# Two attention layers and a mixture of experts on one core: a rotation in three pieces, and expert blocks rolled into each other

## The chip, the core and the metric

The kernel runs on one core of a Trainium2 chip. Its engines are TensorE (PE in the profile; PEld is its weight load), VectorE (DVE), ScalarE (ACT), GpSimd (POOL) and SyncE (SP), which issues the DMAs. The metric is the device time of one execution in microseconds.

## What is computed

Cut to what matters (B, S, H = 4, 512, 256; 2048 tokens):

```python
def attn(x):                       # first layer: 16 query heads, 4 key/value heads of 128
    h = rmsnorm(x) * ln_weight
    q, k, v = h @ Wq.T + bq, h @ Wk.T + bk, h @ Wv.T + bv
    q, k = rope(q), rope(k)        # t * cos + concat(-t2, t1) * sin
    p = softmax(mask(q @ k.T / sqrt(128)))
    return (p @ v) @ Wo.T

def ffn(x):                        # 32 query heads, 8 key/value heads of 64, no rope; then experts
    h = x + attention(rmsnorm(x, ln1_w))
    t = rmsnorm(h, ln2_w)
    w, e = top2(softmax(t @ gate_w))            # 8 experts
    up = relu(t @ w1[e]) * (t @ w3[e])          # 256 -> 1024
    return h + sum over the two e of w * (up @ w2[e])

x = x + layernorm(attn(layernorm(x)))
x = x + layernorm(ffn(layernorm(x)))
```

## The kernel before

All engines run programs written by hand, joined by semaphores. Most products are made in three matmuls of a high and a low part (`hi*hi + hi*lo + lo*hi`). ScalarE makes the high part by a copy, VectorE or GpSimd the low part by a subtraction.

**Attention.** The work is 32 steps: 16 of the first layer (4 batches x 4 groups of heads), then 16 of the second. A step of the first layer has 16 units, one for each of 4 heads and 4 tiles of 128 queries, and each unit is a slot. In slot n TensorE does the scores of unit n (`scores`, L762, and the mask, L768) and turns the probabilities of unit n-6 (`turn`, L776). VectorE takes the maximum of unit n (L1160), inverts the row sum of unit n-2 (L1166) and scales its probabilities (L1172). ScalarE takes the exponential of unit n (L985) and copies turned probabilities (L996). The tables `OWN` and `NORM_...` say in which slot of a step other work stands; `EVENTS` collects them. For the first layer: the key tile of the next step is projected in slot 4 (`project`, L727 to L729), query tiles 0, 1 and 2 of the next step in slots 6, 8 and 14, tile 3 of the step itself in slot 0, v in slot 2 and turned in slot 6 (`turn_v`, L748); value products (`values`, L786) stand in slots 3, 7, 11 and 15, and the two output projections of the step before (`output`, L806 to L808) in slots 10 and 12. Once in four steps normalised rows of the next batch are turned in slots 9 and 13 (`turn_rows`, L739).

Value products, turned v and turned rows share one PSUM bank, `o_bank`. A value product is copied by ScalarE (`oT_hi`, L942) and its low part made by VectorE (`oT_lo`, L1177), one slot after the product; then the bank is free. `values`, `turn_v` and `turn_rows` wait for that, and `output` waits for the last `oT_lo` of its step. Projections and outputs alternate between two other banks.

A query or key projection of the first layer is copied with its bias by ScalarE (`projected`, L962, two buffers). GpSimd multiplies it by the cosines (`times_cos`, L593); VectorE rotates (`rotate`): two halves times sines (L1145, L1147) and the sum (L1154, into `qT` or `kT`). All three stand in VectorE's slot after the projection's, behind the scaling and the `oT_lo` of that slot.

**Experts.** Tokens are sorted into 23 blocks of 256 slots, each of one expert. For a block and each of 8 tiles of 128 hidden columns, `up` is 12 matmuls (L881 to L883), then relu on ScalarE (L1076), the product on VectorE (`gated`, L1349), its high part on ScalarE (`gated_hi`, L1081) and low part on VectorE (`gated_lo`, L1354), then `down`, 6 matmuls (L895 to L899) into a bank of the block. `down` lags `up` by three tiles, so a block is `up` 0 to 7 with `down` 0 to 4 between them, then `down` 5, 6, 7; before `down` 4 the next block's tokens are turned (`turn_block`, L865). The next block's tokens (`take_block`: `slot_hi` L1058, `slot_lo` L1330) and weights (`split_high` L1067 and L1068, `split_low` L1338 and L687, `w2_lo` L697) are split behind tile 4: the weight tiles of block j+1 in passes f = 4 to 11 of block j's loop on ScalarE and VectorE, which runs to `FT + SPLIT_LAG` = 12, so the last four follow the block's own work. SyncE loads the weights of block j when those of block j-2 are split, then that block's tokens, and then stores the result of block j-2 (`next_block`). A loop holds two blocks, as buffers alternate; the 23rd stands alone.

Of the kernel before, what the change touches and what calls it, by code (L numbers as in the profile page):

```python
# [5 lines left out]
F32 = mybir.dt.float32  # L6
# [8 lines left out]
P = 128  # L15
# [32 lines left out]
SPLIT_LAG = 4  # L48
N_GATED = 4
# [97 lines left out]
def splits_at(n):  # L147

    late = [(which, of + 1) for kind, which, of in EVENTS.get(n - 3, []) if kind == "project" and which == T_K]
    soon = [(which, of + 1) for kind, which, of in EVENTS.get(n - 1, []) if kind == "project" and which != T_K]  # L150
    return [(which, of) for which, of in late + soon if of < STEPS]

# [36 lines left out]
def program(nc, x_in, cos_in, sin_in, wa_in, ba_in, oa_in,  # L189
            wb_in, ob_in, ln_in, gate_in, w1_in, w2_in, w3_in, out):  # L190
    with ExitStack() as ctx:
# [524 lines left out]
        def _(pe):  # L716
# [152 lines left out]
            def expert_block(j, par, last=False):  # L869
                def up(f):  # L870
                    dst = up_bank[f % N_UP]
                    cols = slice(f * P, (f + 1) * P)
                    pe.wait_ge(product_ready, FT * j + f + 1)
                    if f in POOL_LOW:
                        pe.wait_ge(w13_pool_ready, FT * j + low_count(f, POOL_LOW))
                    else:
                        pe.wait_ge(w13_ready, FT * j + low_count(f, DVE_LOW))
                    for n in range(2):
                        half = dst[:, n * SLOTS:(n + 1) * SLOTS]
                        for k in range(KT):  # L880
                            pe.matmul(half, w13_hi[:, n, k, cols], slot_hi[:, par, k, :], start=(k == 0), stop=False)  # L881
                            pe.matmul(half, w13_hi[:, n, k, cols], slot_lo[:, par, k, :], start=False, stop=False)  # L882
                            mm = pe.matmul(half, w13_lo[:, n, k, cols], slot_hi[:, par, k, :],  # L883
                                           start=False, stop=(k == KT - 1))
                    mm.then_inc(up_ready, 1)

                def down(f):
                    if f == 0:
                        pe.wait_ge(result_ready, j + 1)
                    pe.wait_ge(w2_ready, FT * j + f + 1)  # L890
                    pe.wait_ge(gated_ready, FT * j + f + 1)
                    i = f % N_GATED
                    for a in range(SA):
                        half, rows = down_bank[par][:, a * H:(a + 1) * H], slice(a * P, (a + 1) * P)
                        pe.matmul(half, gated_hi[:, i, rows], w2_hi[:, f, :], start=(f == 0 and a == 0), stop=False,  # L895
                                  skip_group_check=True)
                        pe.matmul(half, gated_hi[:, i, rows], w2_lo[:, f, :], start=False, stop=False,
                                  skip_group_check=True)
                        mm = pe.matmul(half, gated_lo[:, i, rows], w2_hi[:, f, :], start=False, stop=(f == FT - 1),  # L899
                                       skip_group_check=True)  # L900
                    mm.then_inc(down_done, 1)
# [11 lines left out]
            with pe.Fori(0, BLOCKS // 2) as pair:  # L913
                for par in range(2):
                    expert_block(2 * pair + par, par)
            expert_block(BLOCKS - 1, 0, True)

        @block.scalar
        def _(act):
# [152 lines left out]
            def expert_block(j, par, last=False):  # L1072
                for f in range(FT + SPLIT_LAG):
                    if f < FT:
                        act.wait_ge(up_ready, FT * j + f + 1)
                        act.activation(rectified[:, f % N_UP, :], up_bank[f % N_UP][:, 0:SLOTS], ACT.Relu)\  # L1076
                            .then_inc(relu_ready, 1)
                    if 1 <= f <= FT:
                        g = f - 1
                        act.wait_ge(product_ready, PRODUCT0 + FT * j + g + 1)  # L1080
                        act.activation(gated_hi[:, g % N_GATED, :], gated[:, g % N_GATED, :], ACT.Copy)\  # L1081
                            .then_inc(gated_high_ready, 1)
                    if f == FT and not last:
# [4 lines left out]
            for f in range(FT):  # L1088
                split_high(0, 0, f)
            take_block(0, 0)  # L1090
            with act.Fori(0, BLOCKS // 2) as pair:
                for par in range(2):
                    expert_block(2 * pair + par, par)
            expert_block(BLOCKS - 1, 0, True)
# [4 lines left out]
        def _(dve):  # L1099
# [41 lines left out]
            def rotate(step, t):  # L1141
                n = turn_number(step, t)
                i = n % 2
                dve.wait_ge(*emptied(X_NUMBER["project", t, step]))
                dve.tensor_tensor(times_sin[0:D1 // 2, i, :], projected[D1 // 2:D1, i, :],  # L1145
                                  sinT[D1 // 2:D1, :], ALU.mult)
                dve.tensor_tensor(times_sin[D1 // 2:D1, i, :], projected[0:D1 // 2, i, :],  # L1147
                                  sinT[0:D1 // 2, :], ALU.mult).then_inc(sin_ready, 1)
                dve.wait_ge(sin_ready, n + 1)
                dve.wait_ge(cos_ready, n + 1)  # L1150
                if t < T_K and step:
                    dve.wait_ge(scores_ready, start_of(step - 1) + (t + 1) * GROUP[0])
                dst = qT[:, t, :] if t < T_K else kT[:, step % 2, :]
                dve.tensor_tensor(dst, times_cos[:, i, :], times_sin[:, i, :], ALU.add)\  # L1154
                    .then_inc(q_ready if t < T_K else k_ready, 1)
# [44 lines left out]
            for t in FIRST_TILES:  # L1200
                rotate(0, t)
            for n in range(LAST_SLOT):
# [140 lines left out]
            def expert_block(j, par, last=False):  # L1343
                for f in range(FT + SPLIT_LAG):
                    i, g = f % N_GATED, f - 1
                    if f < FT:
                        dve.wait_ge(relu_ready, FT * j + f + 1)
                        dve.wait_ge(down_done, DOWN0 - N_GATED + FT * j + f + 1)
                        dve.tensor_tensor(gated[:, i, :], up_bank[f % N_UP][:, SLOTS:2 * SLOTS],  # L1349
# [97 lines left out]
```

## Time and profile before

| | |
|---|---|
| three runs, us | 2118.68 median (2111.32 to 2121.69) |
| profiled execution, us | 2119.49, of which span 2117.6 |
| mean granted TensorE clock | 0.954 of 2.4 GHz |
| busy, share of the span | PE 87%, PEld 69%, DVE 74%, ACT 61%, POOL 58% |
| chain that ended last | PE 64%, DVE 15%, ACT 8%, issue 7%, POOL 6% |
| stages, us from the start | start 0 to 44, first attention layer to 694, second to 1536, routing and sorting to 1629, experts to 2056, combining to the end at 2118 |

An engine's busy time counts its instructions, not its waits. The chain follows the work that ended last back from the end, at each step to what released it. A granted clock of 1.00 is TensorE at 2.4 GHz, 0.50 at 1.2 GHz; a value between is a stretch with both. In an order of time, "[0.43 <-DVE gated_lo L1354]" is idle time of the engine ahead of the instruction, and what ended it.

### The profile page before, as it was taken

How to read it: one execution, taken by the hardware profiler on the slowest of the kernel's cores; microseconds unless marked ns; L12 is line 12 of the kernel's file. 1: busy time of each engine (PE TensorE's matmuls, PEld its weight loads, DVE VectorE, ACT ScalarE, POOL GpSimd, SP SyncE). 2: the span in 40 equal slices, each digit the busy share in tenths (PEclk: the TensorE clock that was granted, in tenths of full speed). 3: DMA queues.
4: the chain of work that ended last, by engine and by line, in shares of the span. 5: the costliest groups of instructions: out<-in, count | busy, mean ns of one | idle time of the engine just before them, and what ended most of it. 6: DMA issues, size and time to landing. Idle time of an engine off the chain costs nothing.

```text
span 2117.6 us, 38294 instructions
## 1 busy us (share of the span) xinstructions
PE 1850.3 (87%) x12142; PEld 1470.9 (69%) x12142; DVE 1563.4 (74%) x3685; ACT 1300.5 (61%) x3728; POOL 1231.4 (58%) x1299
## 2 busy tenths in 40 slices
PE   5899899989998999999999999999832999999980
PEld 3666676667766767666766666776632999999980
DVE  6888878887887688778778887778551777777756
ACT  3556555655655677777777777777512667666650
POOL 5534533543454887678767876676016655565645
PEclk9999999999999999999999999999955999999995
DMA  5001100110001100000000000000015455555523
GB/s 219 26 26 35 42 26 26 35 41 26 26 26 41 36 26 26 26 26 26 26 26 26 26 26 26 26 26 11 11 53 213 151 203 208 208 193 188 188 78 111
DMA packets 83269, 147.38 MB, mean 70 GB/s; under 512 B 4656, under 2 KB 60464, under 8 KB 82736
## 3 DMA queue, kind: packets, MB, share of 16 engines
q1 hardware_dynamic: 80048, 137.14, 19.1%
q0 software_dynamic: 3072, 8.39, 1.2%
q8 instruction: 77, 1.26, 0.3%
q14 instruction: 72, 0.59, 0.1%
HBM read 127.16 MB, written 18.35 MB: 69 GB/s over the span
## 4 chain that ended last, share of the span: by engine, by line
PE 64%; DVE 15%; ACT 8%; issue 7%; POOL 6%; DMA 0%; ACTq 0%; POOLq 0%; DVEq 0%
PE bank L766 7%; PE bank L776 7%; PE bank L791 7%; PE bank L881 4%; PE bank L883 4%; PE bank L882 4%; PE bank L806 3%; PE bank L807 3%; PE bank L808 3%; PE bank L786 3%; DVE times_sin L1147 2%; PE bank L727 2%; PE bank L728 2%; PE bank L729 2%; PE bank L762 2%
## 5 line engine op out<-in xcount | busy, mean ns | idle before, releaser
L985 ACT ACTIVATE probs<-bank,negmax 128x128 f32<-128x128 f32 (+3 forms) x768 | 413.6, 539 | 289.1 <-DVE negmax L1160 286.8
L1172 DVE TENSOR_SCALAR probs<-probs,rinv 128x128 f32<-128x128 f32 (+3 forms) x768 | 458.6, 597 | 0.1
L996 ACT ACTIVATE probsT<-bank 128x128 f32<-128x128 f32 (+3 forms) x768 | 341.6, 445 | 172.0 <-PE bank L776 170.3
L1160 DVE TENSOR_REDUCE negmax<-bank 128x1 f32<-128x128 f32 (+3 forms) x768 | 363.3, 473 | 102.8 <-PE bank L768 101.3
L776 PE MATMUL bank<-identity,probs 128*128 128x128 f32 x1920 | 342.5, 277 | 23.5 <-ACT probsT L996 14.9
L593 POOL TENSOR_TENSOR times_cos<-projected,cosT 128x512 f32<-128x512 f32 x80 | 121.0, 1513 | 275.9 <-ACT projected L962 275.9
L776 PEld LDWEIGHTS bank<-identity,probs 128*128 128x128 f32 x1920 | 207.4, 141 | 77.3 <-issue 40.2
L881 PE MATMUL bank<-slot_hi,w_hi 128*128 128x256 f32 x736 | 211.1, 287 | 2.0 <-DVE slot_lo L1330 2.0
L883 PE MATMUL bank<-slot_hi,w_lo 128*128 128x256 f32 x736 | 209.3, 284 | 0.0
L882 PE MATMUL bank<-slot_lo,w_hi 128*128 128x256 f32 x736 | 209.3, 284 | 0.0
L579 POOL TENSOR_TENSOR w_lo<-w_qkv,w_hi 128x256 fp32r<-128x256 f32 x192 | 167.3, 871 | 58.2 <-ACT w_hi L930 47.8
L762 PE MATMUL bank<-kT,qT 128*128 128x128 f32 (+3 forms) x512 | 186.2, 446 | 9.8 <-ACT probs L985 7.2
L626 POOL TENSOR_TENSOR q_hl<-projected,ones 64x512 fp32r<-64x512 f32 x128 | 135.1, 1056 | 96.9 <-issue 85.9
L1177 DVE TENSOR_TENSOR oT_lo<-bank,oT_hi 128x512 fp32r<-128x512 f32 x128 | 88.1, 688 | 134.9 <-ACT oT_hi L942 134.9
L806 PE MATMUL bank<-wo_hi,oT_hi 128*128 128x256 f32 x512 | 155.9, 305 | 27.7 <-issue 26.0
L768 PE MATMUL bank<-causal_b,identity_b 128*128 128x128 bf16 x768 | 174.1, 227 | 0.0
L631 POOL TENSOR_TENSOR q_hl<-projected,q_hl 64x512 fp32r<-64x512 f32 x128 | 167.2, 1306 | 8.8
L727 PE MATMUL bank<-hT_hi,w_hi 128*128 128x512 f32 x384 | 168.2, 438 | 1.6 <-DVE hT_lo L1136 1.6
L985 ACT ACTIVATION_READ_ACCUMULATOR probs<-bank,negmax 128x1 f32 x768 | 162.7, 212 | 0.0
L791 PE MATMUL bank<-probsT,v 128*64 128x512 f32 (+3 forms) x1024 | 153.6, 443 | 1.3 <-ACT probsT L996 1.3
L728 PE MATMUL bank<-hT_lo,w_hi 128*128 128x512 f32 x384 | 152.9, 398 | 0.0
L729 PE MATMUL bank<-hT_hi,w_lo 128*128 128x512 f32 x384 | 152.3, 397 | 0.0
(184 smaller groups left out, 5167.1 us busy)
## 6 DMA issues: line engine op xcount, KB each, us to landing
w_even<-w_in_dram SPq DMA_DIRECT2D x36, 1024.0 KB, 7.1
w_odd<-w_in_dram SPq DMA_DIRECT2D x33, 1024.0 KB, 7.1
w_qkv<-wa_in_dram SPq DMA_DIRECT2D x16, 768.0 KB, 4.4
w_qkv<-wb_in_dram SPq DMA_DIRECT2D x16, 768.0 KB, 4.4
w_o<-oa_in_dram SPq DMA_DIRECT2D x16, 512.0 KB, 3.7
w_o<-ob_in_dram SPq DMA_DIRECT2D x16, 512.0 KB, 3.8
slot_tok<-slot_rows SPq DMA_DIRECT2D x23, 256.0 KB, 9.6
slot_results<-result SPq DMA_DIRECT2D x23, 256.0 KB, 2.2
```

What stands on the lines that cost most here:

```text
L727: pe.matmul(x_bank[:, :], w_hi[:, k, cols], hT_hi[:, slot, k, :], start=(k == 0), stop=False)
L762: pe.matmul(dst[:, 0:w], qT[:, h, q * P:w], kT[:, step % 2, 0:w], start=True, stop=False)
L776: mm = pe.transpose(turn_bank[unit % N_TURN][:, k * P:(k + 1) * P], probs[:, unit % N_PROB, k * P:(k + 1) * P], identity[:, :])
L791: mm = pe.matmul(o_bank[i * D2:(i + 1) * D2, k * P:S], v[:, step % 2, k, kv * D2:(kv + 1) * D2], probsT[:, j % 2, i, k, k * P:S], start=(k ...
L806: pe.matmul(half, oT_hi[:, j, rows], wo_hi[:, j, :], start=(j == 0), stop=False)
L881: pe.matmul(half, w13_hi[:, n, k, cols], slot_hi[:, par, k, :], start=(k == 0), stop=False)
L882: pe.matmul(half, w13_hi[:, n, k, cols], slot_lo[:, par, k, :], start=False, stop=False)
L883: mm = pe.matmul(half, w13_lo[:, n, k, cols], slot_hi[:, par, k, :], start=False, stop=(k == KT - 1))
L985: act.activation(probs[:, i, 0:w], score_bank[unit % N_SCORE][:, 0:w], ACT.Exp, bias=negmax[:, i:i + 1], accum_out=rowsum[:, i:i + 1]).the ...
L996: act.activation(probsT[:, j % 2, i, 0:q + 1, q * P:(q + 1) * P], turn_bank[unit % N_TURN][:, 0:(q + 1) * P].rearrange("p (k n) -> p k n", ...
L1160: dve.tensor_reduce(negmax[:, i:i + 1], score_bank[unit % N_SCORE][:, 0:(Q_ORDER[unit % QT] + 1) * P], AX_X, ALU.max, negate=True).then_in ...
L1172: dve.tensor_scalar(probs[:, i, 0:w], probs[:, i, 0:w], rinv[:, i:i + 1], None, ALU.mult)\
```

## The change

Two parts, independent of each other.

First, `rotate` takes one of three pieces, and a projection in slot n has its pieces in slots n+1, n+2 and n+3 on VectorE, an older projection's piece first. They stand behind `oT_lo` of the slot. The pieces' order of `sin_ready` is counted by `rotated_until`.

Second, the blocks are rolled into each other. The loops over tiles run to 8 only. `down` 5, 6 and 7 of block j-1 stand behind `up` 0, 1 and 2 of block j; `gated_hi` and `gated_lo` of tile 7 stand in the next block's pass 0, the copy of the result in its pass 3; the weight tiles 4 to 7 of a block are split in its own passes 0 to 3, tiles 0 to 3 in passes 4 to 7 of the block before. The next block's tokens are turned behind `up` 5 and split in pass 6. The first block and the last two stand outside the loop of pairs.

```diff
+TURN_AT, TAKE_AT = 5, 6
+PIECES = 3
+def rotations_at(n):
+    return [(which, of, piece) for piece in reversed(range(PIECES))
+            for kind, which, of in EVENTS.get(n - 1 - piece, [])
+            if kind == "project" and which != T_V and layer(of) == 0]
...
 # TensorE
+            def expert_block(j, par, first=False, last=False):
                 pe.wait_ge(block_T_ready, j + 1)
-                for f in range(FT + DOWN_LAG):
-                    if f < FT:
-                        up(f)
-                    if f == FT - 1 and not last:
+                for f in range(FT):
+                    up(j, par, f)
+                    if f == TURN_AT and not last:
                         turn_block(j + 1, 1 - par)
                     if f >= DOWN_LAG:
-                        down(f - DOWN_LAG)
+                        down(j, par, f - DOWN_LAG)
+                    elif not first:
+                        down(j - 1, 1 - par, f - DOWN_LAG + FT)
...
 # ScalarE
+                    if f:
+                        high(j, f - 1)
+                    elif not first:
+                        high(j - 1, FT - 1)
+                    if f == TAKE_AT and not last:
                         take_block(j + 1, 1 - par)
-                    if f >= SPLIT_LAG and not last:
+                    if f < FT - SPLIT_LAG:
+                        split_high(j, par, f + SPLIT_LAG)
+                    elif not last:
                         split_high(j + 1, 1 - par, f - SPLIT_LAG)
...
 # VectorE
-            def rotate(step, t):
+            def rotate(step, t, piece):
...
+                if piece == 0:
+                    dve.wait_ge(*emptied(X_NUMBER["project", t, step]))
+                    dve.tensor_tensor(times_sin[0:D1 // 2, i, :], projected[D1 // 2:D1, i, :],
+                                      sinT[D1 // 2:D1, :], ALU.mult).then_inc(sin_ready, 1)
+                elif piece == 1:
+                    dve.tensor_tensor(times_sin[D1 // 2:D1, i, :], projected[0:D1 // 2, i, :],
+                                      sinT[0:D1 // 2, :], ALU.mult).then_inc(sin_ready, 1)
+                else:
+                    dve.wait_ge(sin_ready, rotated_until(step, t))
+                    dve.wait_ge(cos_ready, n + 1)
...
+                    dve.tensor_tensor(dst, times_cos[:, i, :], times_sin[:, i, :], ALU.add)\
+                        .then_inc(q_ready if t < T_K else k_ready, 1)
...
-                    if kind == "project" and which != T_V and layer(of) == 0:
-                        rotate(of, which)
+                for which, of, piece in rotations_at(n):
+                    rotate(of, which, piece)
...
+                    if f:
+                        low(j, f - 1)
+                    elif stored_before is not None:
+                        low(j - 1, FT - 1)
+                    if f == DOWN_LAG and stored_before is not None:
+                        take_result(j - 1, 1 - par, stored_before)
+                    if f == TAKE_AT and not last:
+                        take_block(j + 1, 1 - par)
+                    if f + SPLIT_LAG in DVE_LOW:
+                        split_low(j, par, f + SPLIT_LAG)
+                    elif f - SPLIT_LAG in DVE_LOW and not last:
+                        split_low(j + 1, 1 - par, f - SPLIT_LAG)
```

VectorE's order in a step of the first layer, slots 7 and 8, as it was (`rinv`, `negmax`, `probs` are the inversion, maximum and scaling of a slot; `times_sin` and `qT` the rotation of query tile 0):

```order
L1166 RECIPROCAL rinv<-rowsum 128x1
L1160 TENSOR_REDUCE negmax<-bank 128x1
L1172 TENSOR_SCALAR probs<-probs,rinv 128x256
L1145 TENSOR_TENSOR times_sin<-projected,sinT 64x512
L1147 TENSOR_TENSOR times_sin<-projected,sinT 64x512
L1154 TENSOR_TENSOR qT<-times_cos,times_sin 128x512
L1166 RECIPROCAL rinv<-rowsum 128x1
L1160 TENSOR_REDUCE negmax<-bank 128x1
L1172 TENSOR_SCALAR probs<-probs,rinv 128x512
L1177 TENSOR_TENSOR oT_lo<-bank,oT_hi 128x512
```

The same two slots on VectorE in the changed kernel:

```order
L1204 RECIPROCAL rinv<-rowsum 128x1
L1198 TENSOR_REDUCE negmax<-bank 128x1
L1210 TENSOR_SCALAR probs<-probs,rinv 128x256
L1192 TENSOR_TENSOR kT<-times_cos,times_sin 128x512
L1181 TENSOR_TENSOR times_sin<-projected,sinT 64x512
L1204 RECIPROCAL rinv<-rowsum 128x1
L1198 TENSOR_REDUCE negmax<-bank 128x1
L1210 TENSOR_SCALAR probs<-probs,rinv 128x512
L1215 TENSOR_TENSOR oT_lo<-bank,oT_hi 128x512
L1184 TENSOR_TENSOR times_sin<-projected,sinT 64x512
```

The key tile's sum has come into slot 7, and of tile 0's rotation only the first instruction is still ahead of `oT_lo`.

VectorE at the end of an expert block as it was, from the low part of tile 7 (`gated_lo`) to the next block's first product (`slot_lo` is the next block's tokens, `w_lo` weight tiles 5 and 7 of the next block; the register instructions set up waits):

```order
L1338 TENSOR_TENSOR w_lo<-w_odd,w_hi 128x4x128
L1354 TENSOR_TENSOR gated_lo<-gated,gated_hi 128x256
L1328 REGISTER_ALU
L1330 SCALAR_TENSOR_TENSOR slot_lo<-bank,ln_w,slot_hi 128x256 x2
L1337 REGISTER_ALU
L1338 TENSOR_TENSOR w_lo<-w_odd,w_hi 128x4x128
L1337 REGISTER_ALU
L1338 TENSOR_TENSOR w_lo<-w_odd,w_hi 128x4x128
L1361 ISA
L1362 COPY result<-bank 128x512
L1348 REGISTER_ALU
L1349 TENSOR_TENSOR gated<-bank,rectified 128x256
```

In the changed kernel the result's copy stands inside the next block, on VectorE in pass 3, with that block's own weight tile 7 behind it:

```order
L1400 TENSOR_TENSOR gated<-bank,rectified 128x256
L1385 TENSOR_TENSOR gated_lo<-gated,gated_hi 128x256
L1390 ISA
L1391 COPY result<-bank 128x512
L1377 TENSOR_TENSOR w_lo<-w_odd,w_hi 128x4x128
L1399 REGISTER_ALU
L1400 TENSOR_TENSOR gated<-bank,rectified 128x256
```

No instruction of a block follows its last product now without a product of the next block between.

## Rows read from the trace of the kernel before

**Rows 1.** Busy time by stage: us, engines' busy (instructions), granted clock, DMA share, GB/s

```profile
95.00:694.00 599.00, 548.46 (x2944) 412.52 (x2944) 488.22 (x1021) 337.34 (x940) 268.23 (x276) 0.97 0.10 31
1650.00:2056.00 406.00, 397.01 (x3250) 390.94 (x3250) 288.85 (x523) 276.94 (x736) 235.66 (x237) 1.00 0.52 182
```

**Rows 2.** Who waited for whom, first layer, 95 to 694 us: total us, times, longest

```profile
PE bank L806 <- issue: 24.5, 10, 2.7
...
PE bank L739 <- DVE oT_lo L1177: 16.3, 8, 3.4
...
PE bank L748 <- DVE oT_lo L1177: 9.6, 14, 0.8
```

**Rows 3.** Order of time, TensorE, one step: start us, us, instruction

```profile
350.30 0.36 PE L806 MATMUL bank<-wo_hi,oT_hi 128*128 128x256 f32 x1 [2.23 <-issue]
...
352.09 0.41 PE L807 MATMUL bank<-wo_lo,oT_hi 128*128 128x256 f32 x1
352.31 0.41 PE L808 MATMUL bank<-wo_hi,oT_lo 128*128 128x256 f32 x1
```

**Rows 4.** Order of time, VectorE, the same step

```profile
345.92 1.68 DVE L1147 TENSOR_TENSOR times_sin<-projected,sinT 64x512 f32<-64x512 f32 x1
347.63 1.10 DVE L1154 TENSOR_TENSOR qT<-times_cos,times_sin 128x512 f32<-128x512 f32 x1
...
349.51 0.68 DVE L1177 TENSOR_TENSOR oT_lo<-bank,oT_hi 128x512 fp32r<-128x512 f32 x1
```

**Rows 5.** Order of time, ScalarE, the same step

```profile
343.83 0.69 ACT L985 ACTIVATE probs<-bank,negmax 128x512 f32<-128x512 f32 x1 [3.28 <-DVE negmax L1160]
...
346.98 0.62 ACT L942 ACTIVATE oT_hi<-bank 128x512 fp32r<-128x512 f32 x1
```

**Rows 6.** Busy time of the stretch behind that wait

```profile
350.50:354.30 3.80, 3.80 (x21) 3.80 (x21) 3.72 (x7) 1.04 (x4) 1.72 (x2) 0.55 0.00 0
```

**Rows 7.** Order of time, TensorE, an expert block's end

```profile
1703.77 0.28 PE L899 MATMUL bank<-w_hi,gated_lo 128*128 128x256 f32 x1
1704.48 0.36 PE L895 MATMUL bank<-w_hi,gated_hi 128*128 128x256 f32 x1 [0.43 <-DVE gated_lo L1354]
1704.67 0.28 PE L897 MATMUL bank<-w_lo,gated_hi 128*128 128x256 f32 x1
...
1705.14 0.28 PE L899 MATMUL bank<-w_hi,gated_lo 128*128 128x256 f32 x1
1705.37 0.35 PE L881 MATMUL bank<-slot_hi,w_hi 128*128 128x256 f32 x1
1705.56 0.28 PE L882 MATMUL bank<-slot_lo,w_hi 128*128 128x256 f32 x1
1705.68 0.28 PE L883 MATMUL bank<-slot_hi,w_lo 128*128 128x256 f32 x1
```

**Rows 8.** Who waited for whom, first step, 44 to 95 us

```profile
PE bank L762 <- ACT probs L985: 5.7, 4, 2.5
```

**Rows 9.** Groups of instructions, experts, 1650 to 2056 us: busy us, mean ns, idle before

```profile
L1081 ACT ACTIVATE gated_hi<-gated 128x256 fp32r<-128x256 f32 x176 | 72.1, 410 | 15.8 <-DVE gated L1349 15.8
...
L1076 ACT ACTIVATE rectified<-bank 128x256 f32<-128x256 f32 x176 | 67.2, 382 | 113.2 <-PE bank L883 113.2
...
L1330 DVE SCALAR_TENSOR_TENSOR slot_lo<-bank,ln_w,slot_hi 128x256 fp32r<-128x256 f32 x42 | 18.1, 470 | 0.0
L1058 ACT ACTIVATE slot_hi<-bank,ln_w 128x256 fp32r<-128x256 f32 x42 | 17.3, 464 | 0.0
```

**Rows 10.** Order of time, SyncE; and busy time of the microsecond after the load's end

```profile
1712.24 1.47 SPq L475 DMA_DIRECT2D w_even<-w_in_dram  x3
...
1723.00:1724.00 1.00, 0.99 (x7) 0.88 (x8) 0.65 (x2) 1.00 (x3) 0.52 (x1) 1.00 0.00 0
```

**Rows 11.** Groups of instructions, rotation's first two, 95 to 694 us

```profile
L1147 DVE TENSOR_TENSOR times_sin<-projected,sinT 64x512 f32<-64x512 f32 x68 | 85.0, 1250 | 0.9
...
L1145 DVE TENSOR_TENSOR times_sin<-projected,sinT 64x512 f32<-64x512 f32 x68 | 63.4, 932 | 6.6 <-ACT projected L962 4.2
```

More of the change, by code:

```diff
@@ L151, in splits_at, with rotated_until @@
     return [(which, of) for which, of in late + soon if of < STEPS]
+PIECES = 3
[3 more added lines that the diff above has]
+            if kind == "project" and which != T_V and layer(of) == 0]
+def rotated_until(step, t):
+    order = [(which, 0, piece) for which in FIRST_TILES for piece in range(PIECES)]
+    for n in range(LAST_SLOT):
+        order += rotations_at(n)
+    order = [e for e in order if e[2] < PIECES - 1]
+    return order.index((t, step, 1)) + 1
 def project_number(step, t):
@@ L867, in turn_block @@
                 mm.then_inc(block_turned, 1)
[L869 to L901, printed above, removed]
@@ new lines, in down @@
+            def down(j, par, f):
+                if f == 0:
+                    pe.wait_ge(result_ready, j + 1)
+                pe.wait_ge(w2_ready, FT * j + f + 1)
+                pe.wait_ge(gated_ready, FT * j + f + 1)
+                i = f % N_GATED
+                for a in range(SA):
+                    half, rows = down_bank[par][:, a * H:(a + 1) * H], slice(a * P, (a + 1) * P)
+                    pe.matmul(half, gated_hi[:, i, rows], w2_hi[:, f, :], start=(f == 0 and a == 0), stop=False,
+                              skip_group_check=True)
+                    pe.matmul(half, gated_hi[:, i, rows], w2_lo[:, f, :], start=False, stop=False,
+                              skip_group_check=True)
+                    mm = pe.matmul(half, gated_lo[:, i, rows], w2_hi[:, f, :], start=False, stop=(f == FT - 1),
+                                   skip_group_check=True)
+                mm.then_inc(down_done, 1)
@@ L912, in _ @@
             turn_block(0, 0)
[L913 to L916, printed above, removed]
+            expert_block(0, 0, first=True)
+            with pe.Fori(0, (BLOCKS - 3) // 2) as pair:
+                for n in range(1, 3):
+                    expert_block(2 * pair + n, n % 2)
+            expert_block(BLOCKS - 2, 1)
+            expert_block(BLOCKS - 1, 0, last=True)
@@ L918, in _ @@
+            for f in range(FT - DOWN_LAG, FT):
+                down(BLOCKS - 1, 0, f)
         @block.scalar
@@ L1070, in split_high, with high @@
                     .then_inc(w13_high_ready, 1)
[L1072 to L1083, printed above, removed]
+            def high(j, f):
+                act.wait_ge(product_ready, PRODUCT0 + FT * j + f + 1)
+                act.activation(gated_hi[:, f % N_GATED, :], gated[:, f % N_GATED, :], ACT.Copy)\
+                    .then_inc(gated_high_ready, 1)
@@ L1094, in _ @@
-            expert_block(BLOCKS - 1, 0, True)
+            expert_block(0, 0, first=True)
+            with act.Fori(0, (BLOCKS - 3) // 2) as pair:
+                for n in range(1, 3):
+                    expert_block(2 * pair + n, n % 2)
+            expert_block(BLOCKS - 2, 1)
+            expert_block(BLOCKS - 1, 0, last=True)
+            high(BLOCKS - 1, FT - 1)
             for b in range(B):
@@ L1200, in _ @@
             for t in FIRST_TILES:
-                rotate(0, t)
+                for piece in range(PIECES):
+                    rotate(0, t, piece)
             for n in range(LAST_SLOT):
```

90 lines of the change are left out of this document (50 added, 40 removed).

## The prediction

> **What bounds the kernel now.** I read the busy time by stage first, then who waited for whom inside two stages, then the order of time around one wait in each. The reader is to see that TensorE sets the pace in both stages that are changed. In the first attention layer, 95 to 694 us, it is busy 548 of 599 us at a mean granted clock of 0.97; in the expert stage 397 of 406 us at 1.00 [rows 1]. So a change gains there only what TensorE waits, or what it loses to the lower clock.
>
> In the first layer the waits have three places [rows 2]: the output projection (L806) 24.5 us in 10 waits, the turning of normalised rows (L739) 16.3 us in 8, the turning of v (L748) 9.6 us in 14: 50.4 us in 14 steps, one of the first two kinds and one of the third in every step. With 3.4 us as the longest, L739 is four waits of up to 3.4 and four of about 0.7. All three operations need `o_bank`, free only after VectorE's `oT_lo` (L1177). One step in detail: TensorE is at a standstill for 2.23 us up to 350.30 [rows 3], that is from 348.07; `oT_lo` begins at 349.51 and takes 0.68 [rows 4]. Directly ahead of it VectorE did the second and third instruction of the rotation of query tile 0, from 345.92 to 348.65 with one slot's small work behind them [rows 4]. ScalarE suffers from the same bursts: its exponential at 343.83 had waited 3.28 us for a maximum [rows 5].
>
> The waits cost twice. After the wait of 2.23 us matmuls of 256 columns start 0.22 us apart (352.09, 352.31) [rows 3] and the stretch has a granted clock of 0.55, nearly all of it 1.2 GHz and not 2.4 [rows 6]; in the expert stage the same width starts 0.12 apart (1705.56, 1705.68) [rows 7]. A mean of 0.97 over 599 us is 18 us of lost work (15 to 21 with the rounding) [rows 1].
>
> In the expert stage each block shows two standstills [rows 7]: the last `down` waits for `gated_lo`, 0.71 us from start to start (1703.77 to 1704.48) and 0.19 for the next; the block boundary takes 0.23 and 0.19. Against 0.12 each that is 0.59+0.07+0.11+0.07 = 0.84 us per block.
>
> **Part A, rotation in pieces.** The same three instructions per projection; none is added, no DMA moves. Pieces 1 and 2 of tile 0 now stand behind `oT_lo`, and the pieces of the key tile stand between the slots' maxima. What leaves the path ahead of `oT_lo` is 345.92 to 348.65, 2.73 us [rows 4]; it would end near 350.19-2.73 = 347.5, ahead of TensorE's 348.07. Its input `oT_hi` was ready at 346.98+0.62 = 347.60 [rows 5], which would be late by 0.1; but that pass stood behind the exponential that had waited 3.28 us, and this maximum now comes ahead of the key tile's second and third piece. So:
> - L806: all of the 24.5 us.
> - L739: the four long ones lose 2.7 each, 10.8; the short ones I leave.
> - L748: the `oT_lo` here stands behind tile 3's rotation, of which no piece leaves the path, but ScalarE no longer stands still behind a burst. Between 0 and 9.6 us; I take 7, nearer the upper end, as 0.6 to 0.8 us per step is small against the 3.28 that ScalarE waited.
> - clock: no drop of it without a long wait is visible around the step shown; 16 of the 18 us, as some of it lay in waits.
> - before 95 us the score matmuls wait 5.7 us for exponentials [rows 8]; I take 2.
>
> Sum 24.5+10.8+7+16+2 = 60. Bounds: nothing, and 24.5+16.3+9.6+21+5.7 = 77.
>
> What becomes late instead: query and key tiles, two slots later. The nearest reader has slack: tile 3, projected in slot 0, is added in slot 3 and first read in slot 12; tile 0, slot 6, is added in slot 9 and read in slot 16. ScalarE's next-but-one projection overwrites `projected`; the closest pair is the key tile (slot 4, added in 7) and tile 1 (slot 8), and ScalarE reaches that pass only behind VectorE's maximum of slot 8. So both cost nothing. VectorE keeps 488 us of work [rows 1], below 599-60 = 539: 91%, so it does not become the bound on the mean.
>
> **Part B, blocks rolled into each other.** Per block the same 144 matmuls and four transposes, one loop fewer round. The last three `down`s of a block stand between the first `up`s of the next, so `gated_lo` of tile 7 has a whole `up` to hide behind, and `slot_lo` is made from tile 6 on. That removes 0.84 us at 22 of 23 blocks, 18.5 us at most. What is late next is `slot_lo`. Behind the end of `up` 6 come the relu 0.38, `gated_hi` 0.41, two `slot_hi` 0.93 and two `slot_lo` 0.94, 2.7 us by their means [rows 9]; TensorE has 24 matmuls of 0.12 = 2.9 us until the next block. A margin of 0.2 us may fail now and then, so I take 17. Bounds 8 (a wait of 0.5 at every block stays) and 18.5.
>
> The weights: the load of block J+2 starts when block J is split. That was some 6.8 us into block J (issue 1712.24 [rows 10], block begun 1705.37 [rows 7]); the splitting of tile 7 now follows `up` 3, 4x1.44+3x0.72 = 7.9 us in, and VectorE's copy of the result, so I put it at 10.9. It is needed behind `up` 4 of the block after: 17.7+10.1+0.7 = 28.5. That leaves 17.6 us, and from 1723 on the DMA engines are idle [rows 10], 10.8 us after the issue. It is hidden; SyncE's store of a result, which stands ahead of the next load in its queue, comes at the same point. ScalarE and VectorE have 277 and 289 us of work in 406 [rows 1].
>
> The sum is made against the profiled execution, 2119.5 us: 2119.5-60-17 = 2042.5; the median of the three runs lies 0.8 us lower, so **2041 us**.
>
> **The rivals.**
> 1. *As summed*, 2041, own range 2023 to 2058. For it: every wait removed stands right behind the work that moves.
> 2. *Waits shift instead of going.* VectorE at 91% with uneven slots: the bursts now delay a maximum or `oT_lo` by a piece, about half of the 50.4 us stays in some other slot and the clock goes on falling. Part A is then 25, the time 2119.5-0.8-25-17 = 2077. Against it: three score banks let TensorE run ahead, and TensorE hardly waits for exponentials today.
> 3. *The shared port.* A rotation instruction takes 0.93 to 1.25 us on the mean [rows 11] and 1.68 at its longest in the step shown [rows 4]. Pieces in separate slots may each meet another GpSimd pass. At 1.68 for all three against some 3.2 now, a step's five rotations cost 9 us more; VectorE's 488/14 = 34.9 us per step becomes 43.9, above the 42.8 that a step takes now, and part A gives nothing: 2102. The Trainium skill, "SBUF — State Buffer", section "Who interferes with whom", says that VectorE and GpSimd hold one port pair by an exclusive lock; by that rule each further piece is a further chance to stand still. Against it: the number of GpSimd passes is the same, and what they can block in all is no larger.
> 4. *Slower: the weight load.* If it took over 17.6 us from its later issue, ScalarE would wait at tile 0's split in each of 21 blocks, relus queued behind it. From about 21.5 us the loss eats both gains; at 22.5 us it is 21x4.9 = 103 us: 2144. The rows show 10.8, so it needs twice that.
> 5. *Nothing happens*: `oT_lo` waits for the value matmuls anyway, and another wait takes the place of `gated_lo`: about 2117.
>
> **How the numbers follow.** Chances: 0.70, 0.15, 0.06, 0.03 and 0.06. The low end is all bounds together, 2119.5-0.8-77-18.5 = 2023; the high end takes in the second case, 2077. Outside are some 0.17. Half a per cent, 10.6 us, is about what a measurement of this kernel can tell from no change; the first three cases are faster by more than that: 0.91; same 0.06, slower 0.03.
>
> **What would show it.** In the new profile: the L806 operation (now L826) without waits over 1 us; granted clock 0.99 or 1.00 through the first layer; steps of about 38.5 us in place of 42.8; ScalarE's waits for a maximum much shorter. In the expert stage no wait of the last `down` for `gated_lo`, and a block 0.7 to 0.8 us shorter, with at most small waits for `slot_lo` at a block's first `up`. I am wrong if the first layer's matmuls wait as much in another place, if rotation pieces grow to 1.7 us each, or if the weights' arrival ends a wait of ScalarE.

## The result and the profile after

The changed kernel takes 2040.15 us (median of four runs, 2038.4 to 2044.55); the kernel before, run beside it, 2119.41 (2111.32 to 2121.69). The ratio is 0.9636, 95% interval 0.9606 to 0.9666, a gain of 79 us. The profiled execution has a span of 2037.7 us where it was 2117.6.

Where the time went, by the first instruction of a stage on TensorE: the second layer's first scores come at 648.96 us, where they came at 710.28, 61.3 us earlier. The second layer takes 834.3 us (835.7 before), routing and sorting 84.5 (82.8). From the first `up` to the last `down` the experts take 408.6 us (427.4), 18.8 less. So both parts gave their share, and nothing else moved by 2 us. (A stage is counted here from its first instruction on TensorE to the first of the next, so the first layer ends later than in [rows 1].)

Two stages, busy time (us, each engine's busy time with its instructions, granted clock, DMA share, GB/s), to be read beside [rows 1]:

```profile
95.00:640.00 545.00, 529.05 (x2952) 398.09 (x2951) 461.63 (x1017) 341.17 (x943) 268.80 (x281) 1.00 0.11 35
1570.00:1976.00 406.00, 406.00 (x3389) 405.91 (x3388) 291.65 (x546) 290.92 (x773) 232.77 (x248) 1.00 0.54 191
```

TensorE is busy 97% of the first layer, not 92, and its clock is 1.00 throughout. In the experts it never stands still in this stretch. Who waited for whom on TensorE, 95 to 640 us, to be read beside [rows 2] (L826 was L806, L759 was L739, L768 was L748):

```profile
PE bank L759 <- DVE oT_lo L1215: 8.6, 8, 1.8
PE bank L826 <- issue: 4.3, 9, 0.8
PE bank L826 <- POOL wo_lo L605: 1.7, 1, 1.7
PE bank L768 <- DVE oT_lo L1215: 1.0, 2, 0.8
```

Of 50.4 us some 16 are left, no wait longer than 1.8 us. Turned v (L768) waits twice in place of 14 times. ScalarE's exponentials still wait for the maximum, but in smaller portions: 142 waits of up to 2.6 us in the same stretch, where 111 waits of up to 4.6 us came to 175.2:

```profile
ACT probs L1011 <- DVE negmax L1198: 152.7, 142, 2.6
```

The rotation's instructions, 95 to 640 us, beside [rows 11] (L1181 was L1145, L1184 was L1147):

```profile
L1181 DVE TENSOR_TENSOR times_sin<-projected,sinT 64x512 f32<-64x512 f32 x67 | 66.3, 989 | 3.2 <-ACT projected L988 1.2
L1184 DVE TENSOR_TENSOR times_sin<-projected,sinT 64x512 f32<-64x512 f32 x67 | 53.5, 799 | 2.1
...
L1192 DVE TENSOR_TENSOR qT<-times_cos,times_sin 128x512 f32<-128x512 f32 x55 | 37.5, 682 | 0.0
...
L1192 DVE TENSOR_TENSOR kT<-times_cos,times_sin 128x512 f32<-128x512 f32 x13 | 16.5, 1267 | 0.0
```

The same instructions became cheaper on the whole: the second product took 1250 ns and takes 799, the first went from 932 to 989. Of the sums the queries' take 682 ns, and only the keys' sum is dear.

An expert block's boundary, TensorE in order of time, beside [rows 7] (L918 is the old L899, L900 to L902 the old L881 to L883): the last matmul of a block (its `down` 7), the first and last of the next block's `up` 3, then its `down` 0. The next block's `up` 0 has begun 6.5 us earlier, at 1655.71, 0.12 us behind a `down` as well.

```profile
1662.07 0.28 PE L918 MATMUL bank<-w_hi,gated_lo 128*128 128x256 f32 x1
1662.19 0.28 PE L900 MATMUL bank<-slot_hi,w_hi 128*128 128x256 f32 x1
...
1663.51 0.28 PE L902 MATMUL bank<-slot_hi,w_lo 128*128 128x256 f32 x1
1663.63 0.28 PE L914 MATMUL bank<-w_hi,gated_hi 128*128 128x256 f32 x1
```

Here every start is 0.12 us behind the one before; the 0.71, 0.23 and 0.19 of [rows 7] are gone.

### The profile page after: what moved, and what is told of

The parts are those of the page before. It is cut to its first block, busy times and chain, and to the rows that moved or that the text cites. A ratio compares the mean times of both kernels' runs of the same rounds, so it can differ in the third digit from the quotient of the medians.

```text
span 2037.7 us, 38179 instructions
## 1 busy us (share of the span) xinstructions
PE 1818.4 (89%) x12142; PEld 1453.7 (71%) x12142; DVE 1528.2 (75%) x3685; ACT 1305.7 (64%) x3728; POOL 1213.3 (60%) x1299
## 4 chain that ended last, share of the span: by engine, by line
PE 77%; DVE 11%; issue 4%; POOL 4%; ACT 4%; DMA 0%; POOLq 0%; ACTq 0%; DVEq 0%
PE bank L796 9%; PE bank L786 8%; PE bank L811 7%; PE bank L806 6%; PE bank L782 5%; PE bank L900 4%; PE bank L901 4%; PE bank L902 4%; PE bank L748 3%; PE bank L747 3%; PE bank L749 3%; PE bank L826 3%; PE bank L827 3%; PE bank L828 3%; PE bank L914 2%
## 5 line engine op out<-in xcount | busy, mean ns | idle before, releaser
L1210 DVE TENSOR_SCALAR probs<-probs,rinv 128x128 f32<-128x128 f32 (+3 forms) x768 | 466.0, 607 | 0.1
L900 PE MATMUL bank<-slot_hi,w_hi 128*128 128x256 f32 x736 | 209.1, 284 | 1.8 <-DVE slot_lo L1369 1.8
L902 PE MATMUL bank<-slot_hi,w_lo 128*128 128x256 f32 x736 | 208.9, 284 | 0.0
L599 POOL TENSOR_TENSOR w_lo<-w_qkv,w_hi 128x256 fp32r<-128x256 f32 x192 | 162.9, 848 | 59.4 <-ACT w_hi L956 49.2
L782 PE MATMUL bank<-kT,qT 128*128 128x128 f32 (+3 forms) x512 | 181.1, 436 | 9.1 <-ACT probs L1011 5.7
L788 PE MATMUL bank<-causal_b,identity_b 128*128 128x128 bf16 x768 | 173.8, 226 | 0.0
L1400 DVE TENSOR_TENSOR gated<-bank,rectified 128x256 f32<-128x256 f32 x184 | 77.2, 420 | 109.8 <-ACT rectified L1106 109.2
L826 PE MATMUL bank<-wo_hi,oT_hi 128*128 128x256 f32 x512 | 149.7, 292 | 8.3 <-issue 6.6
L748 PE MATMUL bank<-hT_lo,w_hi 128*128 128x512 f32 x384 | 152.9, 398 | 0.0
```

The lines of the kernel that those rows point to most:

```text
L748: pe.matmul(x_bank[:, :], w_hi[:, k, cols], hT_lo[:, slot, k, :], start=False, stop=False)
L782: pe.matmul(dst[:, 0:w], qT[:, h, q * P:w], kT[:, step % 2, 0:w], start=True, stop=False)
L1210: dve.tensor_scalar(probs[:, i, 0:w], probs[:, i, 0:w], rinv[:, i:i + 1], None, ALU.mult)\
```

## The experiments

Ratios are to the kernel before, run on the same chip, with the 95% interval.

### The parts one at a time

`lump_first_slot` keeps the rolled blocks and puts the three pieces back into one slot:

```diff
-    return [(which, of, piece) for piece in reversed(range(PIECES))
-            for kind, which, of in EVENTS.get(n - 1 - piece, [])
+    return [(which, of, piece) for kind, which, of in EVENTS.get(n - 1, [])
+            for piece in range(PIECES)
```

> The changed kernel with the three pieces of a rotation put back in one row, into the first slot behind their projection, where the rotation stood before; the expert blocks stay rolled into each other. The first layer should then be back at steps of 42 to 43 us, with the half-clock stretches and the waits of L826 (the output's matmuls) of 2 to 3 us: theory 2119 - 18.8 = 2100 us, ratio 0.991. Rival 1, the pieces became cheaper because they were cut apart (their shares took 0.99, 0.80 and 0.7 to 1.3 us in the changed kernel against 0.93, 1.25 and 1.05): half or more of the gain stays, 2070 or less. Rival 2, the two parts of the change lean on each other: the expert stage is not 408 us but longer.

Measured: 2100.33 us, 0.9915 (0.9889 to 0.9941), as the theory said. Waits of TensorE are those of before (L826 24.6 us in 10), and the pieces last 947, 1242 and 1047 ns as the uncut rotation did. The new code with the old order gives nothing in the first layer; the expert stage, 409.5 us, does not need the first layer's change.

`pieces_alone` is the kernel before with the new `rotate` and its three-slot order, and none of the expert hunks.

> The kernel before with the first layer's rotation in pieces, and its expert blocks as they were. Theory: the parts simply add, 2119.4 - 61.3 = 2058 us, ratio 0.971; the second layer's first scores start at 649 us and the expert stage lasts 427 us from its first up product to its last down product. Rival: the expert stage or the router gains or loses by what the first layer leaves behind, over 2 us away from that.

Measured: 2061.55 us, 0.973 (0.9693 to 0.9766), 3.5 us above the theory. Second layer at 650.35 us, 1.4 later than in the changed kernel, and 837.7 us long, 2.0 more than before; experts 426.1 us. The two gains, 58.6 and 19.9 us, add up to 78.5 against 79.3 measured together.

### What the clock costs by itself

`filled_wait` is the kernel before with work in the wait:

```diff
+            def fill(step):
+                pe.wait_ge(wo_ready, QTILES * (step + 1))
+                number = X_NUMBER["output", 0, step]
+                pe.wait_ge(*emptied(number - N_X))
+                for n in range(16):
+                    pe.matmul(x_banks[number % N_X][:, 0:H], oT_hi[:, 0, 0:P], wo_hi[:, 0, :], start=True, stop=True)
...
+                            fill(of)
                         output(of, which)
```

It is called ahead of the first output of a step, or ahead of turned rows where those come first.

> The kernel before, with 16 more matmuls of 256 columns (about 0.12 us each, 1.9 us together, results overwritten) on TensorE at the place in each first-layer step where it waits 2.2 to 2.7 us for oT_lo. The wait is thus filled with work and nothing else is earlier. It prices the clock by itself. Theory: TensorE no longer idles, the granted clock stays at 1.00 there, and the 16 us put down to the half clock come back: 2103 us, ratio 0.992, with L806 and L739 together waiting under 15 us. Rival, the half clock follows something else than this wait: the clock windows stay as they were and the time is 2119 us, or up to 5 us more where the filling outlasts the wait.

Measured: 2108.52 us, 0.9947 (0.9926 to 0.9967), 11.7 us faster than before with 16 matmuls a step more, but 5.5 us short of the theory. Its waits and its stretch:

```profile
PE bank L748 <- DVE oT_lo L1189: 9.0, 13, 0.8
PE bank L739 <- DVE oT_lo L1189: 8.0, 7, 1.5
PE bank L806 <- issue: 5.6, 10, 0.9
```

```profile
95.00:640.00 545.00, 521.38 (x2966) 397.05 (x2966) 461.12 (x958) 313.07 (x877) 248.95 (x259) 1.00 0.11 32
```

The second layer begins at 696.37 us, 13.9 earlier, though no other engine's work was moved. Steps that took 46.2 us take 43.5, those of 42.0 take 40.5; those at 40.5 to 41.0, which had no half-clock stretch, stay. So the waits have a second price, the half clock behind them, and here 13.9 us of it come back. That is less than the whole price, because the filling outlasts the waits: up to the second layer TensorE stands still 34.2 us, 26.5 less than before, and the 240 filling matmuls in that stretch keep it 32.2. Without them it is busy 597.8 us where it was 617.5.

What the change itself removed is read from the two kernels, from the first scores of the first layer to the first of the second, before and after:

```profile
32.14:710.28 678.14, 617.48 (x3279) 460.23 (x3280) 551.85 (x1154) 381.07 (x1067) 321.33 (x339) 0.96 0.11 35
32.18:648.96 616.78, 594.60 (x3279) 444.82 (x3280) 525.00 (x1154) 385.16 (x1067) 316.58 (x339) 1.00 0.12 38
```

TensorE stood still for 60.7 us and does so for 22.2, 38.5 less; and the same 3279 matmuls keep it busy for 22.9 us less. The granted clock is at one half for 47.8 us of the first stretch and 3.0 us of the second, and half the difference, 22.4 us, is close to the 22.9.

### The place or the cut

`lump_second_slot` has the whole rotation in one row, a slot later (`EVENTS.get(n - 2, [])` in the first diff).

> The changed kernel with all three pieces of a rotation in one row again, but a slot later than before: the rotation of query tile 0 then stands behind oT_lo of head 3 instead of ahead of it, as one lump of 3 us. This tells the cut from the place. Theory (the lump itself holds up a slot's maximum and with it ScalarE's exponential, wherever it stands): waits of the output get short, but TensorE waits elsewhere, steps of 40 to 41 us, some 2065 to 2080 us. Rival, place alone counts (only what stands ahead of oT_lo matters): steps of 38.5 us and 2040 us as in the changed kernel. Rival, every lump costs the same: 2100 us.

Measured: 2064.04 us, 0.974 (0.9703 to 0.9778), 1 us below the range of the theory. Most steps are 39.2 us, also shorter than forecast; the second layer begins at 673.41.

```profile
PE bank L768 <- DVE oT_lo L1215: 10.4, 13, 0.8
PE bank L759 <- DVE oT_lo L1215: 7.7, 8, 1.4
PE bank L782 <- ACT probs L1011: 5.1, 13, 1.8
PE bank L826 <- issue: 2.1, 6, 0.4
```

With the lump behind `oT_lo` of head 3 2.1 us of the output's waits are left and the clock is 1.00: 36.9 of the 61.3 us come from the place alone. Without the cut turned v waits at every step and the scores wait for exponentials 13 times, which they do once in the changed kernel. The other 24.4 us are not the cut alone, as the changed kernel also begins a slot earlier; against `pieces_one_later` below, whose first piece stands in the slot of this lump, the cut is worth 35.9 us (673.41 to 637.52).

`two_slots` has both sine products in the first slot and the sum in the second.

> The changed kernel with the rotation in two lumps: both sine products in the first slot behind the projection, the sum in the second. This asks what the third slot is worth. Theory (it is the length of the lump in a slot that counts: about 3.2 us gave steps of 39.2 in lump_second_slot, about 1 us gives 37.9): a lump of some 1.8 us gives steps of 38.3 to 38.8 us, 2046 to 2056 us. Rival, only the sum's place behind oT_lo counts: 2040 us. Rival, the sine products ahead of oT_lo bring back waits of over 2 us and with them the half clock: 2070 or more.

Measured: 2061.9 us, 0.9725 (0.9703 to 0.9746). Outside the theory's range, between it and the second rival. Two products ahead of `oT_lo` bring back waits of over 2 us, and the clock of 95 to 640 us is 0.98; some steps are 38.35, others 40.8 to 42.7.

```profile
PE bank L826 <- issue: 14.5, 9, 2.2
PE bank L759 <- DVE oT_lo L1215: 11.2, 8, 2.4
```

Both count: what stands ahead of `oT_lo`, and the length of a lump.

### What still waits, and a faster version

`values_first` makes `oT_lo` ahead of the slot's scaling of probabilities, in the first layer:

```diff
+                for kind, which, of in EVENTS.get(n - 1, []):
+                    if kind == "values" and layer(of) == 0:
+                        take_values(of, which)
                 if 0 <= back < ALL_UNITS:
                     normalise(back)
```

> The changed kernel with VectorE's oT_lo put ahead of the normalising of probabilities in the same slot, in the first layer only. What still waits there is L759 (rows turned, 8.6 us in 8 waits) and L826 (4.3 us in 9), on oT_lo. Theory: each of these 17 waits gets shorter by the 0.3 to 0.6 us of one normalising, 5 us in all: 2035 us. Rival, the transposes of the probabilities, now 0.69 us later, wait instead: 2040 us or up to 10 us more.

Measured: 2049.66 us, 0.9659 (0.9636 to 0.9682): the theory failed. L759 still waits 8.1 us, L826 5.7 and L768 3.5, and a step is 0.5 us longer. The rows of VectorE, the changed kernel and then this one, 95 to 640 us, show why:

```profile
DVE oT_lo L1215 <- ACT oT_hi L968: 46.6, 42, 3.3
DVE oT_lo L1215 <- ACT oT_hi L968: 64.3, 43, 3.6
```

In other slots `oT_lo` waits for ScalarE's `oT_hi`. The scaling that stood ahead of it filled a part of that wait; now VectorE stands idle for 17.7 us more, and the scaling and what follows it come later. At the output the gain is lost again: `oT_lo` still begins without a gap, but what stands ahead of it comes later too.

`pieces_one_later` moves every piece on by one slot, `tile0_later` those of query tile 0 alone:

```diff
-            for kind, which, of in EVENTS.get(n - 1 - piece, [])
+            for kind, which, of in EVENTS.get(n - 2 - piece, [])
```

```diff
-    return [(which, of, piece) for piece in reversed(range(PIECES))
-            for kind, which, of in EVENTS.get(n - 1 - piece, [])
+    return [(which, of, piece) for back in reversed(range(PIECES + 1))
+            for kind, which, of in EVENTS.get(n - 1 - back, [])
+            for piece in [back - (which == 0)] if 0 <= piece < PIECES
```

> The changed kernel with every piece one slot later (slots 2, 3 and 4 behind a projection). In the changed kernel the slot before oT_lo of head 3 holds the sum for the keys and the first sine product of tile 0, 2.9 us of VectorE together in the timeline at 121.7 us, and oT_lo is then late by 0.5 to 1.8 us for L826 and L759 (12.9 us in 17 waits). One slot later that slot holds the keys' second sine product alone. Theory: most of these waits go, 2030 to 2034 us. Rival, ScalarE's taking of projection 1, in the slot in which the keys' sum would now stand, waits for that sum and hands the delay to the exponentials and to TensorE: 2045 us or more. Rival, nothing: 2040.

> The changed kernel with tile 0's three pieces alone one slot later, so that the slot before oT_lo of head 3 holds the keys' sum without tile 0's first sine product, and ScalarE's taking of projection 1 waits for nothing new. Theory: oT_lo comes some 1 us earlier, the waits of L759 and L826 fall from 12.9 us to under 5, 2030 to 2035 us. Rival, the slots of the output (tile 0's sum, tile 1's second sine product and the output's addition in one) now hold up a maximum: 2040 to 2050 us.

Measured: 2029.54 us, 0.9574 (0.9553 to 0.9594), and 2030.16 us, 0.9569 (0.9548 to 0.959). Both beat the changed kernel by 10 us, `pieces_one_later` 0.5 us below its theory's range. The second layer begins at 637.52 us in both, and most steps take 37.17 us, where the changed kernel's took 37.6 to 38.2. Of `pieces_one_later`:

```profile
PE bank L759 <- DVE oT_lo L1215: 3.0, 4, 0.7
PE bank L826 <- POOL wo_lo L605: 1.7, 1, 1.7
```

```profile
95.00:640.00 545.00, 537.61 (x3016) 406.19 (x3014) 456.59 (x1033) 348.57 (x962) 263.26 (x288) 1.00 0.11 35
```

L826 waits no more behind `oT_lo`. What was left in the changed kernel came from the slot ahead of it, which held the keys' sum and tile 0's first product. It is enough that the product goes: in `tile0_later` the keys' sum stands there still, 1.27 us on the mean, and the waits of turned rows for `oT_lo` are 3.6 us. The rival's wait is there in `pieces_one_later` (ScalarE's `projected` waits 14.5 us for the keys' sum, 1.2 at most), and TensorE does not show it.

### The margin of the rolled blocks

`block_at_6_7` and `block_at_4_5` change one line:

```diff
-TURN_AT, TAKE_AT = 5, 6
+TURN_AT, TAKE_AT = 6, 7
```

```diff
-TURN_AT, TAKE_AT = 5, 6
+TURN_AT, TAKE_AT = 4, 5
```

> The changed kernel with the next expert block's turn behind up tile 6 (not 5) and its taking behind up tile 7 (not 6), one up tile and one down tile later, about 2.2 us. In the changed kernel slot_lo was ready some 0.1 to 0.2 us before the next block's first up product needed it. Theory: that product now waits 2.0 us for slot_lo at each of 22 boundaries, 44 us, so 2084 us; should these waits halve the granted clock as the first layer's did, up to 24 us more, 2108. Rival, the margin was much wider than the timeline suggests: 2040 us as in the changed kernel.

> The changed kernel with the next expert block's turn and taking one tile earlier, behind up tiles 4 and 5. The margin of slot_lo grows from 0.2 to some 2.4 us. Theory: nothing waited for it, so 2040 us, ratio to the kernel before 0.963 as for the changed kernel, block period 17.7 us. Rival, the tight margin already costs small waits in some blocks: 2 to 5 us faster. Rival, the block's rows have not come in that early and TensorE waits for the load: slower by 1 us or more in each block, 2060 or more.

Measured: 2099.0 us, 0.9899 (0.9873 to 0.9925), between the two figures of its theory, and 2039.45, 0.9624 (0.9598 to 0.9651), as the theory said. One tile later each of 22 boundaries waits (the wait, and a stretch in the middle of the stage):

```profile
PE bank L900 <- DVE slot_lo L1369: 41.4, 22, 1.9
```

```profile
1710.00:1720.00 10.00, 8.65 (x60) 8.68 (x61) 4.66 (x11) 5.17 (x15) 3.50 (x4) 0.83 0.51 176
```

The stage is 468.1 us long, 59.5 more than in the changed kernel: 41.4 of waits, and TensorE is busy 18.2 us longer with the same matmuls; the clock is at one half for 33.6 us of the stage, where it is for 3.4 in the changed kernel. A shift of one `up` and one `down`, 2.16 us, gave waits of 1.88, so the margin was about 0.28 us. In the changed kernel's own rows `slot_lo` ends 0.35 us ahead of that `up` at each of the 22 boundaries. One tile earlier nothing is won: the margin was small and sufficient.

### GpSimd beside VectorE

`cos_twice` has GpSimd make each `times_cos` twice after the first step:

```diff
+                    if step:
+                        link(pool.tensor_tensor(times_cos[:, i, :], projected[:, i, :], cosT[:, :], ALU.mult))
                     pool.tensor_tensor(times_cos[:, i, :], projected[:, i, :], cosT[:, :], ALU.mult)\
```

> The changed kernel with GpSimd's product times_cos (1.55 us) computed twice in each first-layer rotation after the first step; four times a step. VectorE's operations between two SBUF tensors took 0.69 us where GpSimd stood still and up to 1.3 where it worked; those that read PSUM took the same beside it (oT_lo 0.687 and 0.689). Theory (both run on, at about half a VectorE operation's speed while GpSimd works): VectorE's share of 95 to 640 us goes from 85 to about 92%, steps are 0.5 to 1.5 us longer, 2045 to 2060 us. Rival, one locks the other out for its whole length: 4 x 1.5 us of VectorE a step, steps of 42 us or more, 2100. Rival, no contention: VectorE's times as in the changed kernel and 2040 us.

Measured: 2078.44 us, 0.9801 (0.9775 to 0.9827), the number of neither theory nor rival. It is five products more a step, not four. VectorE is busy 485.74 of 545 us (89%), and TensorE's waits for `oT_lo` are back:

```profile
PE bank L828 <- issue: 13.7, 10, 2.6
PE bank L761 <- DVE oT_lo L1217: 11.5, 8, 2.9
PE bank L770 <- DVE oT_lo L1217: 10.3, 13, 0.9
```

The means that the theory rested on misled. The order of time of the changed kernel, VectorE first and then GpSimd over the same stretch, shows how they meet:

```profile
270.21 0.69 DVE L1215 TENSOR_TENSOR oT_lo<-bank,oT_hi 128x512 fp32r<-128x512 f32 x1 [0.50 <-ACT oT_hi L968]
...
271.66 1.66 DVE L1181 TENSOR_TENSOR times_sin<-projected,sinT 64x512 f32<-64x512 f32 x1
...
274.33 0.69 DVE L1184 TENSOR_TENSOR times_sin<-projected,sinT 64x512 f32<-64x512 f32 x1
...
275.84 1.77 DVE L1192 TENSOR_TENSOR kT<-times_cos,times_sin 128x512 f32<-128x512 f32 x1
277.64 1.11 DVE L1181 TENSOR_TENSOR times_sin<-projected,sinT 64x512 f32<-64x512 f32 x1
```

```profile
270.38 0.73 POOL L605 TENSOR_TENSOR wo_lo<-w_o,wo_hi 128x256 fp32r<-128x256 f32 x1
271.25 1.52 POOL L613 TENSOR_TENSOR times_cos<-projected,cosT 128x512 f32<-128x512 f32 x1 [0.15 <-ACT projected L988]
272.73 1.18 POOL L605 TENSOR_TENSOR wo_lo<-w_o,wo_hi 128x256 fp32r<-128x256 f32 x1
275.64 1.42 POOL L613 TENSOR_TENSOR times_cos<-projected,cosT 128x512 f32<-128x512 f32 x1 [1.73 <-ACT projected L988]
277.02 1.18 POOL L599 TENSOR_TENSOR w_lo<-w_qkv,w_hi 128x256 fp32r<-128x256 f32 x1
```

GpSimd's `times_cos` ends at 271.25 + 1.52 = 272.77 and VectorE's product (from 271.66), begun inside it, at 273.32, 0.55 later. The keys' sum ends at 277.61, 0.55 behind the next `times_cos`; the product at 277.64 ends 0.55 behind `w_lo`. GpSimd's `wo_lo` at 272.73, begun while VectorE's product still ran, takes 1.18 where it takes 0.73 at 270.38, beside `oT_lo`, which reads PSUM and is not held up either (0.69). So one of the two stands still until the other's pass ends: not half speed, as I had written, but a wait for the remainder. Over 95 to 640 us 112 of 190 rotation instructions of the kernel before begin inside a pass of `times_cos`, `w_lo` or `wo_lo`, and every one ends 0.54 or 0.55 us behind that pass. In the changed kernel it is 53 of 202, and the other 149 last 0.69 us. All rotation together went from 201.5 to 173.8 us although 12 more instructions fall into the stretch; with `times_cos` twice, 95 of 199 meet a pass, 205.3 us. That is what the Trainium skill states in "SBUF — State Buffer", "Who interferes with whom": an exclusive lock. The rows here bear it out. My rival's price for the lock was wrong: a lock costs only the rest of the pass that is met.

## Why the prediction was right, and where it was not

2041 us forecast, 2040.15 measured; the first rival came true. Where the time would come from was right in both stages. That the sum is right to 1 us is luck: several of its terms missed, and the misses cancel. By its steps:

- **Part A, 60 us: 61.3 in the profiled execution, 58.6 alone.** TensorE stands still 38.5 us less (forecast 24.5 + 10.8 + 7 + 2 = 44) and is busy 22.9 us less (forecast 16, for the clock). The waits were put 6 us too high and the clock 7 too low. The clock's term came from a mean rounded to 0.97, and took 2 us off it; the half clock of 95 to 694 us is 40.7 us, which is 20.4 us of lost work.
- **L806, all of 24.5 us: mis-sized.** 4.3 stayed as waits of at most 0.8, and 1.7 is a new wait for `wo_lo`. "Without waits over 1 us" held for `oT_lo`, not for that one. Most of the 4.3 is in six steps in which VectorE also works on normalised rows there (0.43 or 0.71 us): the waits are 0.47 to 0.80, though the keys' sum takes only 0.68. The forecast rested on one step without that work.
- **L739, 10.8 of 16.3: mis-sized the same way.** 8.6 stayed, so it lost 7.7; 3.0 of the 8.6 are the four short waits, unchanged at 0.74 as forecast. The step that failed is what would be late behind the change: I took 2.73 us out ahead of `oT_lo`, put the end of VectorE's earlier work near 347.5, ahead of TensorE, and left out what moves in: the keys' sum. In seven of 13 steps, among them the four of the long waits, it meets `times_cos` of tile 0 and takes 1.77 us, as in the rows above. `pieces_one_later` and `tile0_later` show what that slot cost: with less in it the waits for `oT_lo` all but go, and 10 us more are won.
- **L748, 7 of 9.6: 8.6.** Its reason, ScalarE no longer held up by bursts, agrees with `lump_second_slot`, where the burst is back and L768 waits 10.4.
- **Steps** were to be 38.5 us; thirteen of them average 38.7. **Clock** 1.00, as forecast.
- **VectorE at 91%: wrong.** It is 85%. The forecast carried the same busy time over, but instructions that meet fewer passes of GpSimd are shorter: one of the rotation takes 0.86 us on the mean where it took 1.06.
- **Rival 2** (waits shift): not in the changed kernel; `lump_second_slot` and `two_slots` are what it looks like, 2062 to 2064. **Rival 3** (the shared port): the mechanism is real, its sign was wrong. Pieces apart from each other meet fewer passes: 53 of 202 instructions, where 112 of 190 did before and 80 of 202 do in `lump_second_slot`. That three in a row run into whatever GpSimd does next is my reading of it; no run tests that by itself.
- **Part B, 17 of at most 18.5: 18.8 in the stage, 17.9 in `lump_first_slot`, 19.9 us in its runs,** so 0.3 over the bound in the profiled execution. The wait for `gated_lo` (9.4 us in 22) is gone at all boundaries, and TensorE's busy time in the stage fell from 417.9 to 408.6 us, as forecast from the starts behind the waits. No wait for `slot_lo` came in the 22 blocks, which I had allowed for with 1.5 us. The margin I summed to 0.2 us measures about 0.28.
- **Rival 4** (weight load): it did not happen, but it was nearer than I said (rows below). **Rival 5** is refuted by both single runs.

For rival 4, a load of weights in the changed kernel and ScalarE's first pass over them:

```profile
1632.38 1.46 SPq L495 DMA_DIRECT2D w_odd<-w_in_dram  x3
1648.87 0.41 ACT L1093 ACTIVATE w_hi<-w_odd 128x256 fp32r<-128x256 f32 x1
```

From the third block on, a load goes out 12.0 to 12.7 us into the block two ahead of its own (forecast 10.9), lands 10.5 to 11.8 us later and is read 15.9 to 16.5 us after it went out (forecast 17.6). So 4.6 to 6.0 us are left.

## What to carry to other kernels

When a tuned engine stops for something another engine makes late, list what stands ahead of that one result in its queue and move it behind; only then cut what remains into portions, and check the slot into which the pieces fall as closely as the one they leave. Price the clock that a wait costs besides the wait: here 23 of 61 us were slower work. Filling the wait with idle work shows the link, but gives back less than the whole where the filling outlasts the wait. Judge contention by single instructions in order of time, not by means.

## What I had not expected

- A wait's second price was not one figure: in 95 to 694 us of the kernel before, 20.4 us of lost work came with 14 long waits of 2.2 to 3.4 us (L806 and L739), in `block_at_6_7` 18.2 us with 22 waits of 1.9, that is 1.5 and 0.8 us for each.
- Moving `oT_lo` ahead by one instruction of 0.3 to 0.6 us made the kernel 9.5 us slower in the runs: where `oT_lo` waits for another engine, what it was moved ahead of now waits with it.
